# GpSimd's weight folds moved behind the group norm, with K and Q first and the group variance in two banks

### Which function is being tuned?

```python
# block 0: linear attention
Q = einsum('bcn,mc->bmn', xf, wq) + bq          # m = 16
K = einsum('bcn,mc->bmn', xf, wk) + bk
V = einsum('bcn,oc->bon', xf, wv) + bv
V = (max(xf) + mean(xf)) * V
Qf, Kf = softplus(Q).T, softplus(K)
KV = einsum('bmn,bcn->bmc', Kf, V)
norm = 1 / einsum('bnm,bm->bn', Qf, sum(Kf) + EPS)
x = x + gamma * einsum('bnm,bmc,bn->bcn', Qf, KV, norm)
# block 1: group norm over 32 groups of 4 channels, then attention
xn = (x - mean) * rsqrt(var + EPS) * gn_gamma + gn_beta
qkv = einsum('oc,bct->bot', w_qkv, xn) + b_qkv
...
# later: token attention, mixture of 8 experts, 8-head attention, wavelet MLP
```

### What was edited?

GpSimd waits for the normalised x before its first fold. On TensorE the products of K and Q stand directly behind their bias; V's bias product moves behind V's products, the product that opens the sum of K moves behind that, and three filler products go. The group variance is formed twice, in banks 7 and 5: ScalarE reads one, VectorE the other. VectorE computes its part from the variance ahead of waiting for ScalarE's root, so that one step fewer follows that wait.

```diff
-        W0_BANK, W0T_BANK, GN_BANK, GMEAN_BANK = (4, 5), 6, 7, 0
+        W0_BANK, W0T_BANK, GN_BANK, GMEAN_BANK, GVAR_BANK = (4, 5), 6, 7, 0, (7, 5)
...
+            pool.wait_ge(xn_done, 1)
             fold(2, "wv", B_ABV)
...
             pe.matmul(PS[:, KQ0_BANK, 0:NCH * 2 * M0], ones[0:1, :],
                       row[:, R_BKQ0:R_BKQ0 + 2 * M0].unsqueeze(1).to_broadcast([1, NCH, 2 * M0]), start=True, stop=False)
-            pe.matmul(PS[:, V0_BANK, 0:NCH * C], ones[0:1, :], row[:, R_BV0:R_BV0 + C].unsqueeze(1).to_broadcast([1, NCH, C]),
-                      start=True, stop=False)
-            pe.matmul(PS[0:M0, KSUM_BANK, 0:C + 1], ones[0:1, 0:M0], epsrow[:, :], start=True, stop=False)
-
             pe.wait_ge(loaded["a"], 16)
...
             i.then_inc(kq0_ready, 1)
             for c in range(NCH):
-                i = pe.matmul(PS[:, V0_BANK, C * c:C * c + C], x_in[:, P * c:P * c + P], in_a[:, A_V:A_V + C],
-                              start=False, stop=(c == NCH - 1))
-            i.then_inc(v0_ready, 1)
-            keep_clock(3, GN_BANK)
+                pe.matmul(PS[:, V0_BANK, C * c:C * c + C], x_in[:, P * c:P * c + P], in_a[:, A_V:A_V + C],
+                          start=(c == 0), stop=False)
+            pe.matmul(PS[:, V0_BANK, 0:NCH * C], ones[0:1, :], row[:, R_BV0:R_BV0 + C].unsqueeze(1).to_broadcast([1, NCH, C]),
+                      start=False, stop=True).then_inc(v0_ready, 1)
+            pe.matmul(PS[0:M0, KSUM_BANK, 0:C + 1], ones[0:1, 0:M0], epsrow[:, :], start=True, stop=False)
...
             pe.wait_ge(gnu_done, 1)
-            pe.matmul(PS[:, GN_BANK, 1:2], gmat, gnu[:, :], start=True, stop=True).then_inc(gvar_ready, 1)
+            for bank in GVAR_BANK:
+                pe.matmul(PS[:, bank, 1:2], gmat, gnu[:, :], start=True, stop=True).then_inc(gvar_ready, 1)
             keep_clock(6, V_BANK)
...
-            dve.wait_ge(gvar_ready, 1)
+            dve.wait_ge(gvar_ready, 2)
             y = y0[:, GN, 0:1]
+            st.link(dve.tensor_scalar(t1[:, GN, 0:1], PS[:, GVAR_BANK[1], 1:2], GN_EPS, -0.5, ALU.add, ALU.mult))
             dve.wait_ge(gy0_done, 1)
-            dve.tensor_scalar(gy[:, :], y, bcol(B_GNG), None, ALU.mult)
-            st.link(dve.scalar_tensor_tensor(t1[:, GN, 0:1], PS[:, GN_BANK, 1:2], GN_EPS, y, ALU.add, ALU.mult))
-            st.link(dve.scalar_tensor_tensor(t2[:, GN, 0:1], t1[:, GN, 0:1], -0.5, y, ALU.mult, ALU.mult))
+            dve.scalar_tensor_tensor(t2[:, GN, 0:1], y, y, t1[:, GN, 0:1], ALU.mult, ALU.mult)
+            st.link(dve.tensor_scalar(gy[:, :], y, bcol(B_GNG), None, ALU.mult))
             st.link(dve.scalar_tensor_tensor(gsc[:, :], t2[:, GN, 0:1], 1.5, gy[:, :], ALU.add, ALU.mult))
```

### What does the profiler show before the change?

How to read it: one execution, slowest core, us unless ns; L and a number is a source line. 1 busy time by engine, 2 the same in 40 slices (tenths; PEclk the granted TensorE clock), 3 DMA queues, 4 the chain that set the end, 5 groups by cost and what they waited for, 6 DMA issues and landing times.

```text
span 101.6 us, 1894 instructions; the slowest of 8 cores (99.9 to 101.6 us)
## 1 busy us (share of the span) xinstructions
PE 93.8 (92%) x675; PEld 80.5 (79%) x675; DVE 58.5 (58%) x191; ACT 49.5 (49%) x116; POOL 26.3 (26%) x53
## 2 busy tenths in 40 slices
PE   5999996698689989999999999999999999999990
PEld 5596884596446559877899999899999999898880
DVE  0203379436871035565938443595579797788921
ACT  3121110335676425561329464944698787751740
POOL 7649189599995000000000000005000000000000
PEclk9999999959999999999999999999999999999999
DMA  2999999950000000000000000000000000000001
GB/s 51 189 307 278 308 314 323 325 197 0 0 0 0 0 0 6 6 0 0 0 0 0 6 0 0 0 0 0 6 0 0 0 0 0 3 6 0 0 0 52
DMA packets 2058, 6.04 MB, mean 59 GB/s; under 512 B 241, under 2 KB 1025, under 8 KB 1794
## 3 DMA queue, kind: packets, MB, share of 16 engines
q1 hardware_dynamic: 1904, 5.77, 18.8%
q10 hardware_dynamic: 146, 0.17, 0.7%
HBM read 5.81 MB, written 0.13 MB: 58 GB/s over the span
## 4 chain that ended last, share of the span: by engine, by line
PE 81%; DVE 12%; issue 2%; ACT 2%; POOL 0%; DVEq 0%; POOLq 0%
PE PS L377 10%; PE PS L670 7%; PE PS L752 4%; PE PS L743 4%; PE PS L443 4%; PE PS L764 3%; PE PS L503 3%; DVE mx L1084 3%; PE PS L434 2%; PE PS L654 2%; PE PS L755 2%; PE PS L729 2%; PE PS L733 2%; PE PS L655 2%; PE PS L659 2%; PE PS L730 2%
## 5 line engine op out<-in xcount | busy, mean ns | idle before, releaser
L377 PE MATMUL PS<-zeros 128*128 128x128 f32 x120 | 18.4, 296 | 1.1 <-POOL zeros L312 1.1
L377 PEld LDWEIGHTS PS<-zeros 128*128 128x128 f32 x120 | 16.6, 209 | 2.0 <-POOL zeros L312 1.1
L367 POOL TENSOR_TENSOR xs_hi<-xs,zeros 128x256 fp32r<-128x256 f32 x1 | 0.7, 729 | 37.6 <-DVE xs L1145 37.6
L670 PE MATMUL PS<-w,hT 128*128 128x128 f32 x64 | 8.4, 277 | 0.0
L670 PEld LDWEIGHTS PS<-w,hT 128*128 128x128 f32 x64 | 7.7, 191 | 0.5 <-issue 0.5
L955 ACT ACTIVATE hT<-PS,in_b 128x256 f32<-128x256 f32 x16 | 6.6, 471 | 3.0 <-PE PS L670 2.9
L1232 DVE SCALAR_TENSOR_TENSOR tok<-PS,comb,tok 128x128 f32<-128x128 f32 x16 | 4.9, 346 | 5.3 <-PE PS L670 5.3
L981 ACT ACTIVATE p<-PS,mn 128x256 f32<-128x256 f32 x16 | 6.7, 474 | 1.1 <-DVE mn L1253 0.6
L343 POOL TENSOR_TENSOR wfold<-wraw 128x1143 f32<-128x1143 f32 x3 | 6.3, 2090 | 0.0
L359 POOL TENSOR_TENSOR w_hi<-w,zeros 128x256 fp32r<-128x256 f32 x8 | 5.8, 728 | 1.1 <-DMA w<-dram_w 1.1
L360 POOL TENSOR_TENSOR w_lo<-w,w_hi 128x256 fp32r<-128x256 f32 x8 | 5.8, 727 | 0.6
(11 more groups left out here) (263 smaller groups left out, 223.7 us busy)
## 6 DMA issues: line engine op xcount, KB each, us to landing
w<-dram_w SPq DMA_DIRECT2D x2, 1024.0 KB, 14.2
wraw<-dram_wv SPq DMA_DIRECT2D x1, 576.0 KB, 6.5
woT<-dram_wo SPq DMA_DIRECT2D x1, 576.0 KB, 8.5
wraw<-dram_wq SPq DMA_DIRECT2D x1, 576.0 KB, 9.9
wraw<-dram_wk SPq DMA_DIRECT2D x1, 576.0 KB, 11.1
wf1raw<-dram_wf SPq DMA_DIRECT2D x1, 256.0 KB, 14.7
wf<-dram_wf SPq DMA_DIRECT2D x1, 256.0 KB, 14.8
in_a<-dram_a SPq DMA_DIRECT2D x1, 208.0 KB, 2.8
```

The lines of the kernel that those rows point to most:

```text
L377: pe.matmul(PS[:, bank, 0:P], zeros[:, 0:P], zeros[:, 0:P], start=True, stop=True)
L670: i = pe.matmul(PS[:, bank, at:at + C], hT[:, e % 2, hc, P * c:P * c + P], w2[:, e, hc, :], start=(hc == 0), stop=(hc == HC - 1))
```

### What were the times without the change?

| what | value |
| --- | --- |
| time, median of 3 runs | 104.19 us |
| the profiled execution's own time | 103.72 us |
| its span on the slowest core (core 3) | 101.6 us |
| spans of the 8 cores | 99.9 to 101.6 us |
| TensorE busy | 93.8 us (92%) |
| VectorE busy | 58.5 us (58%) |
| ScalarE busy | 49.5 us (49%) |
| GpSimd busy | 26.3 us (26%) |
| share of the chain of waits: PE, DVE, ACT | 81%, 12%, 2% |
| mean granted TensorE clock, core 3, from 20 to 24 us | 0.59 |
| the same, core 1 | 1.00 |

### Did it help?

Change in run time: +1.6%.

The changed kernel takes 105.46 us, the median of 4 runs (105.2 to 105.74), against 104.09 us (103.49 to 104.34, 4 runs) for the kernel before. The ratio is 1.0156, with a 95% interval of 1.0111 to 1.0201: slower by 1.6%, where 101.3 us had been forecast, 2.8% less than the 104.19 us then known. Executions over 1.5% above the fastest of the same kernel, or with one die longer at a lower clock, count as slow and are left out of every ratio, though not of the medians.

A forecast was written before the change was run, and what follows sets the result against it. It took one chain of small dependent steps, from the K, Q and V products through the group norm to the product with normalised x, as the bound; 0.7 + 1.3 + 0.9 = 2.9 us gave 101.3 us, range 100.2 to 102.8.

The forecast's parts named there:

- the first term: First TensorE products: K's opening product behind V and the three filler products gone, counted as a gain of 0.7 us.
- the counter-case: Without filler TensorE stays at its lower clock through the first stage, late splits meet the next norm: 105.0 us; slower 0.04.
- The second term: First group norm: folds held back, one step fewer, so the product with the normalised x begins 1.3 us earlier.
- The third term: Slowest core's low granted clock goes as the wait for x closes: 1.3 us, less about 0.4, counted as 0.9.
- The step from cores to the time: The slowest core was to fall in with the others, so the terms' 2.9 us came off the kernel time: 101.3 us.

### Why was the prediction wrong?

The main cause: three filler products of zeros were taken out of TensorE's program behind V's products, and without them the engine reaches its upper clock level later, by some 5 us on six cores and some 10 us on two (an estimate from how long the products of zeros take). With nothing but these three products taken out of the kernel before, the time went from 104.22 to 105.45 us (ratio 1.0141, 1.0051 to 1.0231), which is the time of the whole change (105.46). With them put back into the changed kernel it fell to 104.09 us, and with the old order of the products as well to 103.11 us. Why just these three decide when the clock rises is not shown: with one of them put back no core rose early, though TensorE's pause at that place was closed.

How it costs time: each product of zeros takes 0.47 us at 1.2 GHz and 0.24 us at 2.4. Before the change TensorE was at the upper level by 12 us on seven cores of eight, after it on none; six cores got there by about 17 us and two only past 20 us. The steps from the transposes to the product with the normalised x are a chain through TensorE, fillers included, so on the slowest core that product started at 21.63 us (before: 18.38 us), although the normalised x was ready at 19.28. That is 3.25 us lost. From there to the end the slowest core took 81.8 us, and the slowest core before 83.2 us, since its clock fell from 20 to 24 us. That is 1.45 us won back, which leaves the 1.8 us by which the spans differ (101.6 and 103.4 us). The held folds win nothing on such a core: with only the three products out, the late cores started the product with x at 21.12 to 21.46 us, with the whole change at 21.24 and 21.63 us.

In one execution of the kernel before, the same three fillers took 0.25 us each on seven cores and 0.45 us on the eighth. The Trainium skill, "TensorE: Matmul & The Clock Gate", Part 1, says that the lower rate is the default and activity releases it, and that the moment moves from run to run. The trace agrees that the moment moves, here from core to core; but activity alone did not release it soon, as TensorE was busy for 8.00 of the 8.00 us from 12 to 20 us on the slowest core after the change and its products of zeros still took 0.45 us each.

Point by point:

- The step that failed is the first term: moving the products and dropping the fillers was counted as a gain of 0.7 us. The start of the transposes behind V did move, from 8.37 to between 7.75 and 8.10 us, so 0.3 to 0.6 us. But the fillers were judged only by the time they take and by whether something waits behind them. The forecast also took it that TensorE mostly waits in this stretch; on the slowest core after the change it was the normalised x that waited for TensorE. What the fillers do for the clock further on was left to the counter-case. It is the larger sum by far: from the transposes to the product with the normalised x it took 13.53 us on the slowest core after the change (8.10 to 21.63), and 8.34 us (8.37 to 16.71) on a core of the kernel that has the held folds and the old products, where the clock rises early.
- The counter-case named just this, that TensorE stays at its lower clock through the first stage, with 105.0 us; the whole side of slower had a chance of 0.04. The 105.0 us was not worked out from rows, so that it lies close to the 105.46 measured is in part luck. The rows to price it were there: on one core of the kernel before, three fillers behind 12.2 us still took 0.45 us each, and the output of the first block came at 14.33 us where the others had it at 12.1 to 12.9 us. The other half of the counter-case, late splits meeting the next norm, did not happen: on the slowest core GpSimd's splits and the scaling behind them ended at 39.4 us (forecast: near 36), and that norm's first such step began at 41.97 us.
- The second term, 1.3 us for the held folds, was right in mechanism and in size for the core it was read from. In the kernel before, two short steps of VectorE ended with GpSimd's folds, 1.20 and 1.80 us long; with nothing but the folds held they took 0.36 and 0.16 us. From x to the product with the normalised x, core 3 of the kernel before, where the clock rose early, needed 18.38 - 12.33 = 6.05 us; every early core with the folds held and the variance in two banks needed 4.66 to 4.67 us, so 1.4 us less. The seven early cores before needed 5.20 to 6.40 us, and with the folds held alone it was 4.44 us, so the folds cost such a core 0.8 to 2.0 us. The second variance product moved the product with x back by 0.2 us (4.67 against 4.44), as forecast. The 1.80 us step ended at 17.59 us (15.79 + 1.80) and the fold at 17.58 (15.49 + 2.09); the other step ended at 15.46 us (14.26 + 1.20) and its fold at 15.31 (13.22 + 2.09). The section "Who interferes with whom" of "SBUF — State Buffer" in the Trainium skill says that a VectorE instruction with two SBUF inputs, or one in a two-port mode, blocks until a GpSimd instruction that reads SBUF and came first is done. The 1.80 us step, which has two inputs in SBUF, agrees with that.
- The third term, the low granted clock from 20 to 24 us on three cores, was right: on core 3 it read 0.59 before, and the three cores where it fell had waited 1.47 to 1.89 us for the normalised x, the longest of all. It reads 1.00 on every core with the held folds and the old products, and no core of the four executions of that kernel had 0.983. The stretch had cost 1.45 us (83.22 against 81.77 us from the product with x to the end).
- The step from cores to the time was too kind. With folds held and the old products, six cores ended at 98.4 to 99.3 us, around the 98.7 us that the forecast meant for the slowest, but on two the clock rose only at about 15 us, and they ended at 100.8 and 100.9. In the four executions the slowest core was at 100.8 to 101.1 us, so that kernel takes 103.11 us and not 101.3. Before the change this was covered: a core whose clock rose as late lost little to the folds, and ended at 100.6 us beside others at 101.6.
- Having K and Q first brought nothing that could be seen: VectorE takes V first in both. With the new order and the three fillers behind it the transposes start at 8.89 us and the first block's output comes at 13.09 us on a core with an early rise, against 8.37 and 12.04 us with the old order. That lead of 1.05 us is near the 1.0 us (104.09 against 103.11) by which the two kernels differ; on their slowest profiled cores, where the clock rose in the middle, the product with x began 0.7 us apart (19.79 and 19.12 us).

### What carries over to other kernels?

A filler product is not priced by its own time nor by whether TensorE would wait there anyway: look at how long the same product takes at several places after it, on every core, before taking one out. Where the slowest of eight cores counts, forecast the core on which the clock rises latest, not the median one. An independent GpSimd pass over SBUF is best held until a chain of short VectorE steps is through; here that was worth 0.8 to 2.0 us on a core with an early clock. The kernel with the folds held, the old products and the variance in two banks was 1.0% faster than the one before; how much of that the held folds give alone the times did not show.

### What did the runs show of the hardware?

- The granted clock in the records read 1.00 from 10 to 22 us on a core whose products of zeros took 0.45 us each until 20.5 us. The duration of a repeated product showed the level where the record did not.
- TensorE may be busy all along and stay at 1.2 GHz: in the kernel before it was busy for 4.00 of the 4.00 us from 4 to 8 us, and its products of zeros at 6.88 us still took 0.47 us each; after the change, on core 4, it was busy for 8.00 of the 8.00 us from 12 to 20 us, and they took 0.45 us each.
- One product of zeros in the pause ahead of the transposes raised the clock early on 0 of 8 cores, three on 5 of 8. Closing the pause was not enough.
- A VectorE step over one element per partition took 1.80 us beside GpSimd's fold and 0.16 us without it.
